# Attention scores of a graph layer: src rows ahead of dst rows in each step

## The edit

The two sides change places in every step. TensorE now does K of group `s`, the head-sum transpose of group `s - 1`, V of `s`, the src transposes of `s + 1`, Q of `s`, and the dst transposes of `s + 1`. GpSimd gathers the src rows of a group ahead of its dst rows. VectorE and ScalarE have one inverse root for two sets of rows: chain `q` serves src of group `q` and dst of group `q - 1`, so the first chain has src alone and the last one dst alone. The unread matmuls ahead are 34 and 30 in place of 70 and 18, and the 30 stand between K and V of group 0, ahead of the first dst transposes. The parts of the softmax that run beside the scores start one step later. Cut to its core (the parts left out are the same names with `side` and `chain` in their indices, and the step numbers of the softmax):

```diff
-    WARM, IDLE = 70, 18
-    FIRST, AHEAD = -2, 24
+    WARM, IDLE = 34, 30
+    def chain_of(side, g):
+        return g if side == 1 else g + 1
+    def parts(q):
+        return slice(0 if q >= 1 else 1, 2 if q < EG else 1)
...
 # gpsimd
-                    side, j = n // GT, n % GT
+                    side, j = 1 - n // GT, n % GT
...
 # vector
+            statistics(1, 0)
+            variances(0)
+            inverse_root(0)
+            for s in range(-1, EG):
+                head_sums(s - 1)
+                low_part(s, 0)
+                statistics(0, s + 1)
+                if s == -1:
+                    low_part(0, 1)
+                statistics(1, s + 2)
+                variances(s + 2)
+                inverse_root(s + 2)
+                if s >= 0:
+                    low_part(s + 1, 1)
+                if s == EG - 1:
+                    messages.first_messages(dve)
+                products(s)
+                if s == EG - 1:
+                    head_sums(s)
+                    messages.first_totals(dve)
...
 # scalar
+            root(0)
+            for s in range(-1, EG):
+                if s == EG - 1:
+                    messages.casts(act, 0)
+                high_part(s, 0)
+                normalise(s + 1, 1, (0, 1))
                 key_copy(s, 0)
+                normalise(s + 1, 1, (2, 3))
                 key_copy(s, 1)
+                score_copy(s - 1)
...
                 value_copies(s)
+                if s >= 0:
+                    root(s + 2)
                 high_part(s + 1, 1)
+                if s == -1:
+                    root(1)
+                normalise(s + 1, 0, (0, 1, 2, 3))
...
 # tensor, after the change
+            transpose(0, 1)
+            for s in range(EG):
+                pe.wait_ge(lo_done[1], KD * s + KD)
+                if s >= 1:
+                    pe.wait_ge(v_out, KD * s)
+                    pe.wait_ge(k_out, 2 * s)
+                for j in range(edge_blocks(s)):
+                    ins = rows_by(K[:, j, :], 1, 1, j)
+                    if j % 2 == 1:
+                        ins.then_inc(k_done, 1)
+                head_rows(s - 1)
+                if s == 0:
+                    warm(IDLE)
+                    transpose(0, 0)
+                features_by(V[0], 2, 1, 0, edge_blocks(s) * P).then_inc(v_done, 1)
+                pe.wait_ge(k_out, 2 * s + 1)
+                features_by(V[1], 2, 1, 1, edge_blocks(s) * P).then_inc(v_done, 1)
+                transpose(s + 1, 1)
+                pe.wait_ge(lo_done[0], KD * s + KD)
+                if s >= 1:
+                    pe.wait_ge(prod_done, 2 * s)
+                if s == EG - 1:
+                    messages.first_spread_b(pe)
+                for j in range(edge_blocks(s)):
+                    ins = rows_by(Q[:, j, :], 0, 0, j)
+                    if j % 2 == 1:
+                        ins.then_inc(q_done, 1)
+                transpose(s + 1, 0)
+            messages.first_spread_a(pe)
+            head_rows(EG - 1)
```

More of the change, by code:

```diff
@@ L167, in gpsimd @@
                         pool.wait_ge(h_done[side], g + 1 - XG)
-                    at = g * 2 * GT + n
+                    at = g * 2 * GT + side * GT + j
                     nc.gpsimd.indirect_dma_start(
@@ L180, in vector, with statistics @@
                     .then_inc(w_split, 1)
-            def statistics(g, sides):
+            rows_counted, sets_counted = [0], [0]
+            def statistics(side, g):
                 if not there(g):
                     return
[L185 to L190, removed]
-                    return
[L192 to L209, removed]
+                r, nb = chain_of(side, g) % 4, edge_blocks(g)
@@ new lines, in statistics @@
+                dve.wait_ge(gathered[side][g % XG], 16 * (GT * (g // XG) + nb))
+                for j in range(nb):
+                    nc.vector.bn_stats(stats[:, r, side, j, :], xg[side][g % XG][:, j, :]).then_inc(stats_done, 1)
+                for j in range(nb):
+                    dve.wait_ge(stats_done, rows_counted[0] + j + 1)
+                    ins = nc.vector.bn_aggr(mv[:, r, side, j, :], stats[:, r, side, j, :])
+                ins.then_inc(mv_done, 1)
+                rows_counted[0] += nb
@@ new lines, in statistics, with variances, inverse_root @@
+                sets_counted[0] += 1
+            def variances(q):
+                if 0 <= q <= EG:
+                    dve.wait_ge(mv_done, sets_counted[0])
+                    at = parts(q)
+                    nc.vector.tensor_scalar(veps[:, q % 4, at], mv[:, q % 4, at, :, 1], LN_EPS, None, ALU.add).then_inc(veps_done, 1)
+            def inverse_root(q):
+                if not 0 <= q <= EG:
+                    return
+                r, at = q % 4, parts(q)
+                dve.wait_ge(std_done, q + 1)
+                nc.vector.reciprocal(rstd[:, r, at], std[:, r, at]).then_inc(guess_done, 1)
+                dve.wait_ge(guess_done, q + 1)
+                nc.vector.tensor_tensor(square[:, r, at], rstd[:, r, at], rstd[:, r, at], ALU.mult).then_inc(square_done, 1)
+                dve.wait_ge(square_done, q + 1)
+                nc.vector.scalar_tensor_tensor(square[:, r, at], square[:, r, at], -0.5, veps[:, r, at], ALU.mult, ALU.mult)\
@@ L210, in inverse_root @@
                     .then_inc(slope_done, 1)
-                dve.wait_ge(slope_done, g + 1)
-                nc.vector.scalar_tensor_tensor(rstd[:, r], square[:, r], 1.5, rstd[:, r], ALU.add, ALU.mult)\
+                dve.wait_ge(slope_done, q + 1)
+                nc.vector.scalar_tensor_tensor(rstd[:, r, at], square[:, r, at], 1.5, rstd[:, r, at], ALU.add, ALU.mult)\
                     .then_inc(rstd_done, 1)
-                dve.wait_ge(rstd_done, g + 1)
-                nc.vector.scalar_tensor_tensor(nmr[:, r], mv[:, r, :, :, 0], -1.0, rstd[:, r], ALU.mult, ALU.mult)\
+                dve.wait_ge(rstd_done, q + 1)
@@ L216, in inverse_root @@
+                nc.vector.scalar_tensor_tensor(nmr[:, r, at], mv[:, r, at, :, 0], -1.0, rstd[:, r, at], ALU.mult, ALU.mult)\
                     .then_inc(nmr_done, 1)
@@ L244, in low_part @@
                                             ALU.subtract).then_inc(lo_done[side], 1)
[L246 to L253, removed]
-                    low_part(0, 1)
[L255 to L261, removed]
+            statistics(1, 0)
[6 more added lines that the diff above has]
+                if s == -1:
+                    low_part(0, 1)
+                statistics(1, s + 2)
+                variances(s + 2)
+                inverse_root(s + 2)
+                if s >= 0:
                     low_part(s + 1, 1)
-                    inverse_root(s + 2)
-                    statistics(s + 3, (0,))
-                elif s == EG - 1:
+                if s == EG - 1:
                     messages.first_messages(dve)
-                    products(s)
+                products(s)
+                if s == EG - 1:
                     head_sums(s)
                     messages.first_totals(dve)
[L270 to L276, removed]
                 if s in (3, 4):
@@ L308, in value_copies, with root @@
                         nc.scalar.copy(vt[:, c, bass.ds(s * GR, w)], V[c][:, 0:w]).then_inc(v_out, 1)
[L310 to L313, removed]
+            def root(q):
+                if 0 <= q <= EG:
+                    act.wait_ge(veps_done, q + 1)
+                    nc.scalar.activation(std[:, q % 4, parts(q)], veps[:, q % 4, parts(q)], ACT.Sqrt).then_inc(std_done, 1)
             def score_copy(s):
@@ L324, in normalise @@
                 if there(g):
-                    r = g % 4
+                    r = chain_of(side, g) % 4
                     if 0 in rows:
-                        act.wait_ge(nmr_done, g + 1)
+                        act.wait_ge(nmr_done, chain_of(side, g) + 1)
                         act.wait_ge(gathered[side][g % XG], 16 * (GT * (g // XG) + edge_blocks(g)))
@@ L336, in normalise @@
                         ins.then_inc(h_done[side], 1)
-            for s in range(FIRST, EG):
+            root(0)
+            for s in range(-1, EG):
                 if s == EG - 1:
                     messages.casts(act, 0)
+                high_part(s, 0)
+                normalise(s + 1, 1, (0, 1))
                 key_copy(s, 0)
-                if s == -1 or s >= AHEAD:
-                    normalise(s + 1, 1, (2, 3))
+                normalise(s + 1, 1, (2, 3))
                 key_copy(s, 1)
[L345 to L349, removed]
+                score_copy(s - 1)
                 if s == 10:
@@ L354, in scalar @@
                 value_copies(s)
+                if s >= 0:
+                    root(s + 2)
                 high_part(s + 1, 1)
-                score_copy(s)
-                if s < AHEAD:
-                    root(s + 2)
+                if s == -1:
+                    root(1)
+                normalise(s + 1, 0, (0, 1, 2, 3))
                 if s == EG - 1:
```

(19 more changed lines are left out.)

## The program it belongs to

```python
h = relu(layernorm(x))
Q, K, V = h @ Wq, h @ Wk, h @ Wv                      # per node, 8 heads
scores = einsum('ehd,ehd->eh', Q[dst], K[src]) * SCALE # per edge
w = exp(scores - max over the edges of a dst)
w = w / (sum over the edges of a dst + 1e-8)
out = sum over the edges of a dst of V[src] * w
out = layernorm(h + out @ Wo_w + Wo_b)                 # gain, bias
x = x + layernorm(out + gelu(out @ ffn_w1 + b1) @ ffn_w2 + b2)
```

## The kernel as it stood

| what | before |
| --- | --- |
| time, median of 3 runs | 1772.44 us (1763.14 to 1779.97) |
| the profiled execution: its own time, its span | 1763.95 us, 1762.1 us |
| TensorE matmul busy, of the span | 1642.6 us (93%) |
| VectorE, ScalarE, GpSimd busy, of the span | 86%, 75%, 72% |
| mean granted TensorE clock | 0.966 |
| matmul busy, 205 to 216 us, and granted clock | 10.67 of 11 us, 1.00 |
| matmul busy, 216 to 227 us, and granted clock | 7.34 of 11 us, 0.77 |
| matmul busy, 348 to 359 us, and granted clock | 10.66 of 11 us, 1.00 |
| matmul busy, 700 to 1100 us, and granted clock | 400.00 of 400 us, 1.00 |

### One profiled run, no edit

One profiled execution on the slowest core, in us unless ns is written; L12 is line 12 of the kernel. 1 busy time (PEld: TensorE's weight loads), 2 busy tenths in 40 slices (PEclk: granted clock), 3 DMA queues, 4 the chain that ended last, 5 costly groups with the idle time before them and its releaser, 6 DMA issues.

```text
span 1762.1 us, 31098 instructions
## 1 busy us (share of the span) xinstructions
PE 1642.6 (93%) x10401; PEld 1461.2 (83%) x10401; DVE 1513.3 (86%) x4615; ACT 1320.0 (75%) x2419; POOL 1267.2 (72%) x1281
## 2 busy tenths in 40 slices
PE   3888888898897999999999999999999999999997
PEld 2777777776665999899899899899998998998997
DVE  1576657677682899999999999999999999999997
ACT  1565657555444888888888888888888888888884
POOL 7355546406566788888888888888888888888883
PEclk7899989899898999999999999999999999999999
DMA  5488658514334677777777777777777777777761
GB/s 172 165 306 298 215 186 294 210 33 143 124 99 122 137 175 168 181 175 172 176 174 177 174 172 179 173 169 180 176 167 183 176 169 178 174 175 175 173 138 67
DMA packets 95280, 303.91 MB, mean 172 GB/s; under 512 B 16236, under 2 KB 21834, under 8 KB 95120
## 3 DMA queue, kind: packets, MB, share of 16 engines
q0 software_dynamic: 42336, 138.54, 38.4%
q1 hardware_dynamic: 52784, 163.38, 26.5%
HBM read 134.61 MB, written 118.53 MB: 144 GB/s over the span
## 4 chain that ended last, share of the span: by engine, by line
PE 84%; issue 5%; DVE 4%; ACT 4%; another core or an unknown queue 2%; DMA 1%; SPq 0%; DVEq 0%; POOLq 0%; POOL 0%; ACTq 0%
PE banks L941 31%; PE banks L930 31%; PE banks L381 7%; PE banks L916 5%; PE banks L887 3%; PE banks L403 3%; ACT a_hs L333 1%; PE banks L389 1%; PE banks L902 1%; PE banks L373 1%; DVE c_total L799 1%; PE banks L874 1%; ACT a_htd_hi L301 1%; PE banks L881 1%
## 5 line engine op out<-in xcount | busy, mean ns | idle before, releaser
L941 PE MATMUL banks<-d_w_hi,d_act_hi 128*128 128x256 f32 x1564 | 454.1, 290 | 0.0
L941 PE MATMUL banks<-d_w_hi,d_act_lo 128*128 128x256 f32 x1564 | 436.7, 279 | 0.0
L941 PE MATMUL banks<-d_w_lo,d_act_hi 128*128 128x256 f32 x1564 | 436.0, 279 | 0.0
L1148 ACT ACTIVATE vt<-vt,d_zx_nmr,d_zx_rstd 128x256 f32<-128x256 f32 x391 | 223.1, 595 | 141.6 <-POOL d_zx_nmr L1267 141.6
L930 PE MATMUL banks<-d_zt_hi,d_w_hi 128*128 128x512 f32 (+1 forms) x784 | 310.4, 396 | 2.2 <-DVE d_zt_lo L1023 2.2
L930 PE MATMUL banks<-d_zt_lo,d_w_hi 128*128 128x512 f32 (+1 forms) x784 | 310.3, 396 | 0.0
L930 PE MATMUL banks<-d_zt_hi,d_w_lo 128*128 128x512 f32 (+1 forms) x784 | 310.1, 395 | 0.0
L941 PEld LDWEIGHTS banks<-d_w_hi,d_act_lo 128*128 128x128 f32 x1564 | 294.6, 188 | 0.0
L941 PEld LDWEIGHTS banks<-d_w_hi,d_act_hi 128*128 128x128 f32 x1564 | 294.4, 188 | 0.0
L941 PEld LDWEIGHTS banks<-d_w_lo,d_act_hi 128*128 128x128 f32 x1564 | 294.0, 188 | 0.0
L1249 POOL TENSOR_TENSOR vt<-vt,d_g_row 128x1024 f32<-128x1024 f32 x98 | 287.2, 2931 | 2.9 <-ACT vt L1148 2.9
(11 more groups left out here) (169 smaller groups left out, 3692.6 us busy)
## 6 DMA issues: line engine op xcount, KB each, us to landing
agg_scratch<-vt SPq DMA_DIRECT2D x100, 512.0 KB
vt<-in_x SPq DMA_DIRECT2D x97, 512.0 KB, 4.2
vt<-agg_scratch POOLq DMA_DIRECT2D x97, 512.0 KB, 5.4
vt<-vt POOLq DMA_DIRECT2D x97, 512.0 KB, 7.4
out<-vt SPq DMA_DIRECT2D x97, 512.0 KB, 2.9
a_xd<-in_x,a_idx POOLq DMA_INDIRECT x98
a_xs<-in_x,a_idx POOLq DMA_INDIRECT x98
score_scratch<-a_score SPq DMA_DIRECT2D x98, 4.0 KB
```

Of the source, the lines that this page charges most:

```text
L941: ins = nc.tensor.matmul(Y[s % 2][:, j, :], a[:, c, j * P:(j + 1) * P], w[:, c, :], start=False, stop=(c == KF - 1 and w is w2_lo), skip_g ...
L1148: ins = nc.scalar.activation(zn[gz % 2][:, j, :], z[gz % ZR][:, j, :], ACT.Identity, bias=zx_nmr[:, at % NR, 0, j:j + 1], scale=zx_rstd[:, ...
```

## Forecast, written ahead of the run

The prediction took TensorE to bound the score stage, with the node stage unchanged. Gains of 8 us (waits), 3 us (earlier start) and 4 us (opening crawl) sum to 15 us: 1772 - 15 = 1757 us, between 1730 and 1778 us.

## Timing with the edit

New time over old: 1.0031, so close to no change.

The change made the kernel slightly slower. Over 34 runs of each, the medians are 1767.92 us before and 1773.80 us after; the ratio is 1.0031, with a 95% interval of 1.0017 to 1.0044.

What follows compares the result with a forecast made beforehand.

Steps and rivals of the forecast that it cites:

- TensorE bounds the score stage: Score stage: TensorE sets its length; head-sum transposes run from 63.1 to 386.9 us, 13.5 us a step over 24 intervals.
- 60 us lie in disturbed steps: Score stage: an undisturbed step takes 10.97 us, so about 24 x 2.5 = 60 us are extra; no matmul is removed.
- I expect its stretches to move rather than to vanish: Score stage: the 25.0 us loss with no releaser named, inside matmul runs at a lowered clock, would shift, not disappear.
- I count 8 of these 15 us as gained: Score stage: of TensorE's waits for normalised src rows (7.9 us) and src low part (7.3 us), 8 us would go.
- TensorE was to begin 3 us earlier: Opening: with src alone in the first chain, its statistics need not wait for dst; some 3 us gained.
- the crawl of the opening: Opening: slow transposes after 70 unread matmuls, some 20 us, may shrink with 34; 4 us counted as a mean.
- The strongest way to the other side: 30 unread matmuls and tighter TensorE use bring one or two 10 us crawls, 1790 us; slower by over 1% given 0.10.

## Review

### Why the prediction was wrong

The main cause of the measured outcome is the gathers. When GpSimd issues gathers for some 10 us on end (a row of eight, 0.30 us apart), TensorE's results come 3 to 7 us late, and ScalarE and VectorE stand still; such a time is a late stretch. The new order of the step lets the gathers fall into more such rows. Counted from the end of step 0 to the last head-sum transpose, the kernel before takes 323.8 us, against 261.6 us with the gathers of groups 3 to 24 (of 0 to 24) left out: it loses 62 us to them. The new order takes 339.1 against 259.8 us and loses 79 us. These 17 us more, less the 2 us by which its steps are shorter without those gathers, are the 15.3 us that the change costs in the score stage. About 6 of them come back at its end and in the message stage; 9.3 us are left between the two profiled executions, and 5.9 us between the medians. Without those gathers the two orders are 3 us apart (1689.33 and 1692.16 us), within the intervals; with a pause of 1.7 us behind each four gathers both take some 0.977 of the time before. With the eight gathers of a group brought into one row, by one more wait in the old order and by gathering dst ahead of src in the new one, they go to 1.021 and 1.018.

The forecast was 15 us less, and 5.9 us more were measured. That 1773.80 us still lies within the stated 1730 to 1778 us, and within 1% of the time before (given 0.48), is no merit of the mechanism: the loss in the steps was partly made up behind them, of which the prediction said nothing.

Point by point:

- TensorE bounds the score stage, and 60 us lie in disturbed steps; of these stretches the prediction said "I expect its stretches to move rather than to vanish". The size was right, but the 60 us were carried over as a constant, with no cost for the new order in the sum. This step failed. They depend on how gathers follow one another: they went from 62 to 79 us, and the steps of over 11.4 us from 13 of 24 to 17 of 24.
- Of the waits of TensorE for data the prediction said "I count 8 of these 15 us as gained", as the making of the high and low parts of either side is covered by other matmuls. This term was too large as well. The parts are covered, but without the gathers a step takes 10.8 us in place of 10.9, which is 1.8 us over the stage. By the timeline the waits with a named releaser were in the main tails of late stretches and not a cost of their own. In the new order they moved to the dst rows and grew (36.3 us from 60 us on to the end of the stage). When this wait was removed, by giving dst its own inverse root and normalising it ahead of the V copies, the kernel went to 1.015, as its gathers then stood in rows of eight, all but the last four.
- TensorE was to begin 3 us earlier, with src alone in the first inverse root. The src normalisation did start at 16.90 us in place of 20.77. Nothing came of it, since the transposes' results reached ScalarE at 42.42 us, behind the opening's gathers, 28 in a row, the last of which was issued at 37.13 us. In the kernel before the row has 32, the last at 42.52 us, and the results came at 48.46.
- Fewer unread matmuls were to shrink the crawl of the opening, by 4 us. That late stretch ended 6.0 us earlier (ScalarE had its first transposed rows at 42.42 against 48.46 us), and 3.8 us of that went into the 30 unread matmuls, now between K and V of group 0. Step 0 ends at 63 us in both kernels. The crawl came in the main from the gathers: with 24 of them in a row in both orders, and none behind, the results came at 39.02 us with 70 unread matmuls and at 37.13 us with 34, so these, and all else that the orders differ in there, made 1.9 us.
- The strongest way to the other side was given as one or two more late stretches, 1790 us. This was the direction that came, at 6 us over the median in place of 18, and more late stretches did come. Its reason, tighter use of TensorE and the unread matmuls, was not what the runs showed.

What is not settled: why this order makes longer rows is only read from the timeline. Behind the opening, rows of eight or more number 14 after the change and 12 before when pauses of up to 1.1 us count as none, and 19 and 13 when pauses of up to 1.5 us do. In the new order ScalarE normalises the dst rows last in the step, and this frees their slots; in the stretch shown the src slots were free by then, so that eight gathers followed at once. A run that separates this further was not made. Why the opening's late stretch went on to 45.16 us in the old order with pauses is open, too. It was also not tried whether shorter rows with shorter pauses are better.

### What to carry to other kernels

When an engine that is meant to be the bottleneck shows stretches with no releaser named, or its readers wait for work that is recorded as over, look for what runs beside them before reordering its work. Leaving out one kind of neighbour (here the late gathers) shows in one run what such stretches cost in all: 76 us, five times what the reordering could move. Gathers issued as early as slots allow bunch up; spacing them made the kernel 2.2% faster, with one instruction of no other use behind each four, on an engine that had the time.

### What the runs showed of the hardware

- Gathers from GpSimd hold up TensorE's results and not those of ScalarE or VectorE, whose instructions keep their durations in late stretches (0.52 us for one normalised block, 1.07 us for two copies). Behind the opening, rows of four with pauses of 1.7 us gave few late stretches, and rows of eight about one each. In the opening, with 24 gathers and none after, results came at 37.1 us (new order) and 39.0 us (old order), 4.6 and 6.4 us after the last gather was issued.
- Table fills issued by SyncE did nothing to TensorE: with the late gathers left out it was busy for 15.33 of 16 us at a DMA share of 1.02. A late stretch of the kernel before had 4.34 of 8 us at a share of 0.38.
- The granted clock falls in or behind a late stretch and not ahead of it: in the kernels before and after the change and in the old order with rows of eight, TensorE had stood idle for part of the 5 us ahead of each of its 38 falls from 60 us to the end of the score stage. With rows of eight in the old order TensorE was busy for 1.62 of the 5 us from 202 to 207 us at full clock (2.4 GHz), and was then granted 0.50 (1.2 GHz) from 207 to 210 us. In that kernel the score stage from 45 us on has some 111 us at half clock, with the late gathers left out 3.4 us. The Trainium skill, "TensorE: Matmul & The Clock Gate", section "What's actually happening", describes the half clock as what an idle TensorE is put to, and the trace agrees: 3.38 us of idle time in those 5 us came ahead of the fall. So the clock is a follower here.
- How gathers reach TensorE was not shown. The Trainium skill, "DMA: Bandwidth & Descriptors", section "SWDGE vs HWDGE vs iDMA", states that GpSimd writes the descriptors of its own DMAs to rings in SBUF, while those of SyncE's DMAs are made by hardware. No run here shows whether these writes are what holds up TensorE.
